# Two stacked recurrent layers: VectorE's waits for GpSimd placed on ScalarE, and bias matmuls spread over the steps

### Which function is being tuned?

```python
# layer 1, prev_c = 0 at the start
a = x_t @ Wx + b + prev_h @ Wh
i, f, o = sigmoid(a[:, :H]), sigmoid(a[:, H:2*H]), sigmoid(a[:, 2*H:3*H])
g = tanh(a[:, 3*H:])
next_c = f * prev_c + i * g
next_h = o * tanh(next_c)
# x1 = x + all next_h
# layer 2
hid, out = split(sigmoid(concat([x1_t, h]) @ w_W + w_b))
mem = x1_t @ wx_W + wx_b + hid * (h @ wh_W + wh_b)
h_new = out * h + (1 - out) * tanh(mem)
# result = x1 + all h_new
```

### Which lines change?

Two waits leave the head of VectorE's slot and are put at the head of ScalarE's first slot of a chunk. VectorE writes the ring buffers only after results of ScalarE that come behind these waits. `biases_in` now does one bank: banks 0 and 3 (g with hid, and i) are begun in the first slot of a chunk, bank 1 (f with out) in the second and bank 2 (o with cand and mem) in the third. The input matmuls are dealt anew around them: between o and hid the slots now have 4, 8, 8 and 12 input matmuls instead of 0, 12, 12 and 12; behind cand they have 4, 4, 4 and 12 instead of 4, 4, 4 and 8.

```diff
--- before.py
+++ after.py
@@ -262,6 +262,12 @@
             def slot(t):
                 u = t - LAG
                 c, tt = t // CH, t % CH
+
+
+                if tt == 0 and c >= 2 and t < STEPS:
+                    act.wait_ge(x1_sum, c - 1)
+                if tt == 0 and u // CH >= 2:
+                    act.wait_ge(out_ready, u // CH - 1)
                 if t < STEPS:
                     act.wait_ge(z_i_ready, t + 1)
                     act.activation(i_gate[:, :], z_i[:, :], ACT.Sigmoid, scale=1 / ACC)
@@ -345,11 +351,6 @@
                 c, tt = t // CH, t % CH
                 p0, p1 = c % 2, (c - LAG // CH) % 2
                 l0, l1 = t < STEPS, 0 <= u
-
-                if l0 and tt == 0 and c >= 2:
-                    dve.wait_ge(x1_sum, c - 1)
-                if u > 0 and (u - 1) % CH == 0 and (u - 1) // CH >= 2:
-                    dve.wait_ge(out_ready, (u - 1) // CH - 1)
                 if l0:
                     dve.wait_ge(i_summed, t + 1)
                     add_parts(z_i, s_i[p0][:, tt], z_i_ready)
@@ -412,10 +413,10 @@
             def tile(n, q, k, m):
                 return wparts[n][:, q, k, m * P:(m + 1) * P]
 
-            def biases_in(par):
-                for banks, first, count in BANKS:
-                    mm(banks[par][:, 0:count * SECTION].rearrange("p (n q) -> p n q", q=PART)[:, :, 0], bias_rows[:, :],
-                       chosen[:, first * SPAN:(first + count) * SPAN], start=True)
+            def biases_in(par, n):
+                banks, first, count = BANKS[n]
+                mm(banks[par][:, 0:count * SECTION].rearrange("p (n q) -> p n q", q=PART)[:, :, 0], bias_rows[:, :],
+                   chosen[:, first * SPAN:(first + count) * SPAN], start=True)
 
             def first_layer(par):
                 return [(s[par], j, m) for s, ms in ((s_g, G), (s_i, I), (s_f, F), (s_o, O)) for j, m in enumerate(ms)]
@@ -451,7 +452,8 @@
 
             pe.wait_ge(chosen_ready, 6)
             pe.wait_ge(bias_ready, 1)
-            biases_in(0)
+            for n in range(len(BANKS)):
+                biases_in(0, n)
             pe.wait_ge(lo_ready, 1)
             pe.wait_ge(x_split, 1)
             inputs(first_layer(0), "wx0", x_of(0), 0, M0 * PER)
@@ -493,14 +495,23 @@
                     pe.wait_ge(mem_ready, u)
                 if t < STEPS:
                     recurrent(s_o[p0][:, tt], O, "wh0", h0_parts).then_inc(o_summed, 1)
-                if tt == 0 and (more or have_x1):
-                    biases_in(other)
-                if tt == 1:
-                    first_inputs(4, 16)
-                if tt == 2:
-                    first_inputs(20, 32)
-                if tt == 3:
-                    second_inputs(4, 16)
+
+                if more or have_x1:
+                    if tt == 0:
+                        biases_in(other, 0)
+                        first_inputs(0, 4)
+                        biases_in(other, 3)
+                    if tt == 1:
+                        first_inputs(8, 12)
+                        biases_in(other, 1)
+                        first_inputs(12, 16)
+                    if tt == 2:
+                        first_inputs(20, 24)
+                        biases_in(other, 2)
+                        first_inputs(24, 28)
+                    if tt == 3:
+                        first_inputs(28, 32)
+                        second_inputs(4, 12)
 
                 if u >= 0:
                     if u == 0:
@@ -518,13 +529,13 @@
                         pe.wait_ge(z_o_ready, t + 1)
                     recurrent(s_cand[p1][:, tt], CAND, "wh1", h1_parts).then_inc(mem_terms, 1)
                 if tt == 0:
-                    first_inputs(0, 4)
+                    first_inputs(4, 8)
                 if tt == 1:
                     first_inputs(16, 20)
                 if tt == 2:
                     second_inputs(0, 4)
                 if tt == 3:
-                    second_inputs(16, M1 * PER)
+                    second_inputs(12, M1 * PER)
 
             for t in range(SLOTS):
                 slot(t)
```

### What did one profiled run look like?

The page is one execution under the profiler, slowest core; times in us unless marked ns, Lnnn a source line. Parts: engine busy times, 40 slices in busy tenths (PEclk is TensorE's granted clock), DMA queues, the critical chain, the costliest instruction groups (busy, mean ns, idle before and its releaser), DMA issues.

```text
span 1281.1 us, 86943 instructions
## 1 busy us (share of the span) xinstructions
PE 1139.2 (89%) x36360; PEld 1032.8 (81%) x36360; DVE 1121.4 (88%) x8208; ACT 884.1 (69%) x4102; POOL 312.5 (24%) x1074
## 2 busy tenths in 40 slices
PE   4899999999999999999999999999999999999995
PEld 3788888888888888888888888888888888888884
DVE  5888888888888888888888888888888888888886
ACT  4677777777777777777777777767777776777774
POOL 3122222222221222221222221222222222212211
PEclk8999999999999999999999999999999999999997
DMA  6000000000000000000000000000000000000000
GB/s 248 4 8 8 9 4 9 8 8 9 8 4 9 8 9 9 4 8 8 9 8 8 5 8 8 9 8 9 4 9 9 8 8 9 4 8 9 8 9 6
DMA packets 6072, 17.64 MB, mean 14 GB/s; under 512 B 784, under 2 KB 4912, under 8 KB 5296
## 3 DMA queue, kind: packets, MB, share of 16 engines
q1 hardware_dynamic: 5680, 12.09, 2.5%
HBM read 7.89 MB, written 4.19 MB: 9 GB/s over the span
## 4 chain that ended last, share of the span: by engine, by line
PE 63%; DVE 31%; issue 4%; ACT 1%; DMA 0%; DVEq 0%; POOLq 0%; POOL 0%; ACTq 0%
PE b_g_hid L410 24%; PE b_i L410 17%; PE b_o_mem L410 12%; PE b_f_out L410 10%; DVE z_hid L301 8%; DVE h_parts L383 6%; DVE h_parts L391 5%; DVE z_out L301 4%; DVE h_all L385 3%; DVE h_parts L339 1%; DVE h_parts L335 1%; DVE z_i L301 1%; DVE h_all L329 0%; DMA stage<-wx 0%; DVE wx_parts L296 0%
## 5 line engine op out<-in xcount | busy, mean ns | idle before, releaser
L410 PE MATMUL b_g_hid<-h_parts,wh_parts 128*128 128x32 f16 x8192 | 367.0, 177 | 18.8 <-DVE h_parts L339 18.5
L410 PE MATMUL b_o_mem<-h_parts,wh_parts 128*128 128x32 f16 x8192 | 360.0, 176 | 0.0
L410 PE MATMUL b_f_out<-h_parts,wh_parts 128*128 128x32 f16 x8192 | 360.0, 176 | 0.0
L410 PEld LDWEIGHTS b_g_hid<-h_parts,wh_parts 128*128 128x128 f16 x8192 | 274.8, 96 | 58.9 <-DVE h_parts L339 41.0
L410 PE MATMUL b_i<-h_parts,wh_parts 128*128 128x32 f16 x4096 | 187.6, 178 | 107.2 <-DVE h_parts L391 90.4
L410 PEld LDWEIGHTS b_o_mem<-h_parts,wh_parts 128*128 128x128 f16 x8192 | 277.4, 96 | 0.0
L410 PEld LDWEIGHTS b_f_out<-h_parts,wh_parts 128*128 128x128 f16 x8192 | 277.4, 96 | 0.0
L410 PEld LDWEIGHTS b_i<-h_parts,wh_parts 128*128 128x128 f16 x4096 | 136.4, 96 | 167.9 <-DVE h_parts L391 167.9
L241 POOL TENSOR_TENSOR xs<-h_all,xs 128x64 f32<-128x64 f32 x128 | 40.8, 319 | 912.3 <-DVE h_all L385 912.3
L267 ACT ACTIVATE i_gate<-z_i 128x16 f32<-128x16 f32 x512 | 110.5, 216 | 143.5 <-DVE z_i L301 143.5
L301 DVE TENSOR_REDUCE z_i<-b_i 128x16 f32<-128x32 f32 x512 | 98.2, 192 | 79.1 <-PE b_i L410 50.0
(11 more groups left out here) (55 smaller groups left out, 2217.7 us busy)
## 6 DMA issues: line engine op xcount, KB each, us to landing
out<-xs SPq DMA_DIRECT2D x32, 128.0 KB, 1.7
xs<-x SPq DMA_DIRECT2D x1, 3840.0 KB, 17.0
stage<-wx SPq DMA_DIRECT2D x1, 1024.0 KB, 4.8
stage<-wh SPq DMA_DIRECT2D x1, 1024.0 KB, 5.6
stage<-wx SPq DMA_DIRECT2D x1, 768.0 KB, 7.0
stage<-wh SPq DMA_DIRECT2D x1, 768.0 KB, 8.4
xs<-x SPq DMA_DIRECT2D x1, 256.0 KB, 5.1
bias<-biases SPq DMA_DIRECT2D x2, 8.0 KB, 4.3
```

The costliest lines, as they stand in the source:

```text
L410: return nc.tensor.matmul(o, w, rhs, start=start, stop=True, skip_group_check=True)
```

### What were the times without the change?

| what | value |
|---|---|
| time, median of 3 runs | 1285.36 us (1284.99 to 1286.09) |
| profiled execution, its own time | 1283.11 us |
| its span in the trace | 1281.1 us |
| busy share: PE, PE weight load, VectorE, ScalarE, GpSimd | 89%, 81%, 88%, 69%, 24% |
| chain that ended last: PE, VectorE, issue, ScalarE | 63%, 31%, 4%, 1% |

### What did the forecast say?

Layer one's recurrence, slots of PE and VectorE in turn, was taken to set the time. Gains of 0.13 and 0.08 us per chunk, 26 us, would give 1259; about 4 us off the gain for remaining biases gave 1263 us, range 1257 to 1277.

### Faster or slower?

The kernel now needs 0.6% more time.

The changed kernel takes 1293.18 us (1292.88 to 1293.33) against 1285.38 us before: a ratio of 1.006, 95% interval 1.0042 to 1.0077. It is slower, where 1263 us was forecast.

The account below looks back on a forecast made before the run.

Parts of the forecast that it names:

- VectorE's waits for GpSimd cost 0.07 us each although GpSimd was long done: Head of VectorE's first two slots: z_i starts 0.47 us after b_i with a wait, 0.40 without; the wait is on the path.
- The waits cost ScalarE nothing, as it has nothing to do ahead of z_i: Head of ScalarE's first slot of a chunk: the same two waits, moved there from VectorE, were claimed to cost nothing.
- The first slot gains 0.13 us, from the wait and the biases together: First slot of a chunk: 2.48 us was to fall to the floor of 2.35, a gain of 0.13 us.
- Hid is at most 0.10 us late in slots one to three, since no slot has more than two biases: PE's hid in slots one to three: each slot trades inputs against biases, so hid starts at most 0.10 us late.
- About 0.10 us of lateness is absorbed: First slot before the change: about 0.10 us of hid's lateness disappears in VectorE's wait for the cell's tanh.
- Four more input matmuls at the end of the fourth slot: PE at the end of slot four: the further inputs were to go into PE time that waits for h0.
- The way to a slower kernel: PE: 64-row to 128-row weight changes paid in three slots, 0.18 us more per chunk, 1308 us; chance of slower 0.07.
- The sum: Per chunk: 0.13 us for the first slot and 0.08 for the second, 0.21 us over 126 chunks, 26 us.

### Why was the prediction wrong?

A slot is one step, four make a chunk. In the kernel before, the third slot, with neither a wait for GpSimd nor a bias matmul, lasts 2.35 us; this is called the floor. There hid, the PE's first matmuls of layer 2, starts 1.21 us after the slot's start (b_i); what is later than that is called late.

**The main cause.** The changed kernel is 0.6% slower because the four bias matmuls, whose weights have 64 rows, stand in four places between matmuls with weights of 128 rows instead of in one, and the PE loses time at each change of the row count: 0.10 us going in and 0.14 coming out for one bias matmul. So hid starts late in three slots of a chunk instead of in one. With these weights padded by zeros to 128 rows, and the same matmuls in the same order, the kernel took 1256.18 us, 2.2% less than before the change, and the four slots read in its trace lasted 2.34 to 2.36 us; with 64 rows it took 1293.18. Why the PE loses time at such a change, no row shows.

**VectorE's waits for GpSimd cost 0.07 us each although GpSimd was long done: right.** VectorE's first step of a slot, z_i, started 0.47 us after b_i with such a wait ahead of it and 0.40 without. The GpSimd sums that the slots at 600.12 and 602.60 us waited for had ended 9.5 to 10.2 us ahead of them (at 590.63 and 592.37). After the change z_i starts 0.40 us after b_i in the first slot too, and with the waits alone moved the kernel took 1275.23 us against 1284.06.

**The waits cost ScalarE nothing, as it has nothing to do ahead of z_i: right in the result, not in the reason.** ScalarE's first step of the slot, the sigmoid of i, starts 0.31 us after z_i with the two waits ahead of it and 0.22 without, so they cost nearly 0.09 us there too. That delay is hidden, as the product of i and g waits for the tanh of g anyway and starts 0.69 and 0.68 us after z_i. With the waits moved and nothing else the second slot fell from 2.43 to 2.35 us, the floor.

**The first slot gains 0.13 us, from the wait and the biases together: wrong.** It grew from 2.48 to 2.52. With the waits alone moved it still lasted 2.47, so the wait was hidden behind the biases. It reached the floor only where the biases cost less: at 2.35 us with weights of 128 rows, and at 2.35 to 2.37 with its two biases side by side.

**Hid is at most 0.10 us late in slots one to three, since no slot has more than two biases: the step that failed.** It was 0.28, 0.16 and 0.20 us late. The step took the cost of the four biases as something that can be divided by dealing them out. It is mostly a cost of the two changes at the ends of a run. The trace before had the sign of it:

```profile
601.02 0.28 PE L410 MATMUL b_g_hid<-chosen,bias_rows 64*128 64x128 f16 x1
...
601.10 0.31 PE L410 MATMUL b_f_out<-chosen,bias_rows 64*128 64x128 f16 x1
...
601.37 0.26 PE L410 MATMUL b_i<-chosen,bias_rows 64*128 64x64 f16 x1
```

The first two bias matmuls followed each other 0.08 us apart, but from the last, with 64 columns only, to hid at 601.56 it was 0.19. With the waits alone moved it was 0.19 as well (617.55 to 617.74), though the values of VectorE that hid needs were complete at 617.45, so it was not these that the PE waited for.

**About 0.10 us of lateness is absorbed: right.** Lateness of 0.28, 0.16 and 0.20 made the slots 0.17, 0.04 and 0.08 us longer than the floor, so 0.11 to 0.12 is absorbed each time. Four more input matmuls at the end of the fourth slot cost nothing, as forecast: it lasted 2.36 us.

**The way to a slower kernel was named, the change of row count, but at 0.07 far too low a chance.** It was sized at 2.48 us in each of three slots, 1308 us in all; they lasted 2.52, 2.39 and 2.43, as hid was less late behind a single bias (0.16 and 0.20 us) than behind the four of the kernel before (0.23). Putting the first slot's two biases side by side, and so changing the row count once less each way in a chunk, brought the kernel from 1293.18 to 1270.32 us.

**The sum.** Expected were 0.21 us less per chunk, 26 us, with 4 taken off. Moving the waits alone gained 8.8 us; dealing the biases alone, with the waits left on VectorE, lost 13.2 (1297.28 us against 1284.06). With the biases dealt, moving the waits gained only some 4 to 5. That leaves a loss of about 8; 7.8 was measured.

### What carries over to other kernels?

A small matmul's price can lie in its neighbours: before splitting a group, see in the timeline what its first and its last member cost against those within, since a cost at the ends is paid again for each piece. Here operands padded to their neighbours' shape, from 64 to 128 rows, could be dealt out with the four slots read at the floor; of the unpadded ones, two cost less side by side than apart. No run pads the weights and leaves the four biases in one place, so what the dealing itself is worth is not shown. A wait that is always satisfied still costs the engine that it stands on; it can be placed on another engine, where its cost is hidden behind something that is waited for anyway.

### What did the runs show of the hardware?

One matmul with a 64-row weight among matmuls with 128-row weights cost 0.24 us more than one padded to 128 rows, several times the 0.07 us that the padded one took from its start to the next. Two 64-row matmuls of this kind side by side started 0.08 us apart. A wait for a semaphore that had long reached its value delayed VectorE's next operation by 0.07 us, in two slots of each chunk; two such waits together delayed ScalarE's next one by 0.08 to 0.09 us. While GpSimd split the next 16 steps of x, VectorE's operations beside it were longer: with the first slot's biases side by side, its scan of the cell took 0.36 us (at 607.61) where the trace of the kernel after has 0.23 in a usual slot, and that slot lasted 2.63 us instead of about 2.38. That the one causes the other was not tested.
